# Scores of causal attention by pairs of heads, each in its own 64-row half of TensorE

### What is the reference?

```python
h = _rmsnorm(x, ln1_w)                     # on a core: 16 images, 256 tokens, 64 channels
q = (h @ wq.T).reshape(Bx, Tx, 4, 16)      # four heads of 16
k = (h @ wk.T).reshape(Bx, Tx, 2, 16)      # two heads, each used twice
v = (h @ wv.T).reshape(Bx, Tx, 2, 16)
q = q * cos + _rotate_half(q) * sin
k = k * cos + _rotate_half(k) * sin
scores = jnp.einsum('bhtd,bhsd->bhts', q, k) / 4
scores = jnp.where(causal, scores, -1e30)
att = jax.nn.softmax(scores, axis=-1)
y = jnp.einsum('bhts,bhsd->bhtd', att, v)
```

### Which lines change?

For the even units alone, `scores` now issues a unit and the next one together. It first writes both masks, then the eight score matmuls in turn for the two heads. A matmul reads only the 64 rows in which its head lies: heads 0 and 1 are in rows 0 to 63, heads 2 and 3 in rows 64 to 127, and the other head's 32 rows of that half are still zeros. The order of the heads becomes 0, 2, 1, 3, so that the two heads of a pair are in different halves. The wait for the exponentials, and with it for a free bank, is now for unit n-2 and not n-3, counted from the first unit of the pair. Loads of the queries and the reads of the probabilities follow the new order; all other engines do the same work as before.

```diff
--- before.py
+++ after.py
@@ -1388,6 +1388,8 @@
     G = sb("g", [128, 64])
     GT_ROWS = [sb(f"gt_rows{k}", [128, 64]) for k in range(GROUPS)]
 
+    HEAD_ORDER = [0, 2, 1, 3]
+    PLACE = [HEAD_ORDER.index(head) for head in range(4)]
     pA, pB = banks[6:8]
     pS = [banks[0], banks[1], banks[5]]
     first_cos, first_sin = (pS[0], pS[1]), (pS[2], pB)
@@ -1436,8 +1438,8 @@
         sp.wait_ge(S["heads_cleared"], 64)
         for t in range(GROUPS):
             sp.wait_ge(S["qc_ready"], 2 * t + 2)
-            for h in range(4):
-                wait(sp, "scores_ready", 12 * (t - 1) + (9 + h))
+            for h in HEAD_ORDER:
+                wait(sp, "scores_ready", 12 * (t - 1) + (9 + PLACE[h]))
                 r = slice(32 * h, 32 * h + 32)
                 sp.dma_start(QH[h][r], QC[r]).then_inc(heads_loaded[h], 16)
             yield
@@ -1652,7 +1654,8 @@
 
         def scores(t, u, n):
 
-            part, head = divmod(n, 4)
+            part = n // 4
+            heads = HEAD_ORDER[n % 4:n % 4 + 2]
             if t == 0 and n == 0:
                 pe.wait_ge(S["prep_act"], 7)
                 pe.wait_ge(before["ht_ready"], GROUPS)
@@ -1661,27 +1664,29 @@
                 pe.wait_ge(before["second_scaled"], 4 * GROUPS)
             if n == 0:
                 pe.wait_ge(S["kr_ready"], 2 * t + 2)
-            wait(pe, "exp_ready", 12 * t + (n - 2))
+            wait(pe, "exp_ready", 12 * t + (n - 1))
+            for m in range(2):
+                dst = pS[(n + m) % 3]
+                if part == 0:
+                    nc.tensor.matmul(dst[:], ident_b[:], mask_b[:, 0, :], start=True, stop=False)
+                else:
+                    nc.tensor.matmul(diagonal(dst[:]), ident_b[:], diagonal(mask_b[:, 1, :]), start=True, stop=False)
             if part == 0:
-                nc.tensor.matmul(pS[n % 3][:], ident_b[:], mask_b[:, 0, :], start=True, stop=False)
-            else:
-                nc.tensor.matmul(diagonal(pS[n % 3][:]), ident_b[:], diagonal(mask_b[:, 1, :]), start=True, stop=False)
-            if part == 0:
-                pe.wait_ge(heads_loaded[head], 16 * (t + 1))
-            q, k = QH[head], KR[u % 2]
-            if part == 0:
-                for m in range(4):
-                    o = 256 * (m // 2)
-                    last = nc.tensor.matmul(pS[n % 3][:, 128 * m:128 * m + 128], q[:, m % 2, o:o + 128], k[m % 2][:, o:o + 128],
-                                            start=False, stop=(m == 3))
-            else:
-                o = 256 * (part - 1)
-                for i in range(2):
-                    for kb in range(2):
-                        m = 256 * i + 128 * kb
-                        last = nc.tensor.matmul(pS[n % 3][:, m:m + 128], q[:, i, o + 128:o + 256], k[i][:, o + 128 * kb:o + 128 * kb + 128],
-                                                start=False, stop=(i == 1 and kb == 1))
-            last.then_inc(S["scores_ready"], 1)
+                for head in heads:
+                    pe.wait_ge(heads_loaded[head], 16 * (t + 1))
+            k = KR[u % 2]
+            last = [None, None]
+            for b in range(4):
+                for m, head in enumerate(heads):
+                    r = slice(64 * (head // 2), 64 * (head // 2) + 64)
+                    if part == 0:
+                        i, queries, keys = b % 2, 256 * (b // 2), 256 * (b // 2)
+                    else:
+                        i, queries, keys = b // 2, 256 * (part - 1) + 128, 256 * (part - 1) + 128 * (b % 2)
+                    last[m] = nc.tensor.matmul(pS[(n + m) % 3][:, 128 * b:128 * b + 128], QH[head][r, i, queries:queries + 128],
+                                               k[i][r, keys:keys + 128], start=False, stop=(b == 3))
+            for m in range(2):
+                last[m].then_inc(S["scores_ready"], 1)
 
         def transpose_probs(t, n):
 
@@ -1714,7 +1719,7 @@
                     first, final = kb == 0, kb == 1
                 o = 128 * (2 * j + i)
                 for head in range(4):
-                    moving = PTS[(4 * (u % 2) + 4 * part + head) % 8][:, 128 * b:128 * b + 128]
+                    moving = PTS[(4 * (u % 2) + 4 * part + PLACE[head]) % 8][:, 128 * b:128 * b + 128]
                     last = nc.tensor.matmul(pYT[32 * head:32 * head + 32, o:o + 128], VT[u % 2][:, 2 * j + kb, 2 * i + head // 2, :],
                                             moving, start=first, stop=final)
             last.then_inc(S["pv_mm"], 1)
@@ -1822,7 +1827,7 @@
 
         def step(t, u):
             for n in range(12):
-                if has(t):
+                if has(t) and n % 2 == 0:
                     scores(t, u, n)
                 if n == 1 and has(t - 1):
                     values(t - 1, u + 1, 1)
```

### Where does the old version spend its time?

One profiled execution on the slowest core, in us unless ns is written; L12 is line 12 of the kernel. 1 busy time (PEld: TensorE's weight loads), 2 busy tenths in 40 slices (PEclk: granted clock), 3 DMA queues, 4 the chain that ended last, 5 costly groups with the idle time before them and its releaser, 6 DMA issues. The chain is left out here.

```text
span 536.4 us, 11581 instructions; the slowest of 8 cores (529.1 to 536.4 us)
## 1 busy us (share of the span) xinstructions
PE 466.0 (87%) x4212; PEld 283.9 (53%) x4212; DVE 370.3 (69%) x712; ACT 298.9 (56%) x706; POOL 286.1 (53%) x264
## 2 busy tenths in 40 slices
PE   1699999999997987487998999998878799999997
PEld 1354555555553445367877788787523244444443
DVE  1645889888989895967795876976475654544453
ACT  2476677766834663546685596686552533443442
POOL 0058797797622332665454463756391744466550
PEclk9999999999999998867998999999888999999999
DMA  8990052350000006501130030168002246667600
GB/s 219 345 314 2 2 158 55 106 159 1 2 2 2 1 1 143 180 17 25 31 89 2 12 70 2 41 134 171 4 0 72 60 101 123 142 132 148 131 20 21
DMA packets 18951, 43.41 MB, mean 81 GB/s; under 512 B 6992, under 2 KB 7248, under 8 KB 17872
## 3 DMA queue, kind: packets, MB, share of 16 engines
q1 hardware_dynamic: 18896, 42.68, 31.3%
HBM read 37.30 MB, written 1.18 MB: 72 GB/s over the span
## 5 line engine op out<-in xcount | busy, mean ns | idle before, releaser
L2317 PE MATMUL bank<-h,d_wsb 64*128 64x512 f32 x176 | 89.1, 633 | 10.2 <-DVE d_hidden L2375 7.3
L2272 ACT ACTIVATE d_silu<-bank 128x512 f32<-128x512 f32 x88 | 52.4, 597 | 78.5 <-PE bank L2318 73.9
L1455 POOL TENSOR_TENSOR c_pr<-c_pr,c_rsum 128x512 f32<-128x512 f32 x48 | 50.3, 1049 | 57.0 <-DVE c_rsum L1913 56.7
L1568 ACT ACTIVATE c_pr<-bank,c_mx 128x128 f32<-128x128 f32 (+1 forms) x128 | 52.5, 428 | 35.6 <-DVE c_mx L1906 35.5
L2318 PE MATMUL bank<-d_gate_slots,d_wsb 64*128 64x512 f32 x128 | 65.9, 634 | 0.0
L2375 DVE TENSOR_TENSOR d_more_hidden<-d_silu,bank 128x512 f32<-128x512 f32 x56 | 38.4, 686 | 37.2 <-ACT d_silu L2272 37.0
L681 DVE TENSOR_TENSOR a_prod<-bank,a_q 128x512 f32<-128x512 f32 x64 | 43.9, 685 | 24.7 <-PE bank L589 23.9
L2317 PEld LDWEIGHTS bank<-h,d_wsb 64*128 64x128 f32 x176 | 29.8, 189 | 45.2 <-issue 17.9
L437 ACT ACTIVATE a_wbc<-bank 128x512 f32<-128x512 f32 x64 | 34.6, 594 | 33.5 <-PE bank L611 33.5
L2250 POOL TENSOR_TENSOR d_gate_slots<-h,d_gate_slots 128x512 f32<-128x512 f32 x32 | 41.4, 1303 | 13.6 <-DMA d_gate_slots<-gate_lines 13.6
L1906 DVE TENSOR_REDUCE c_mx<-bank 128x2 f32<-128x512 f32 (+1 forms) x48 | 32.5, 681 | 18.1 <-PE bank L1682 13.7
(11 more groups left out here) (245 smaller groups left out, 1143.5 us busy)
## 6 DMA issues: line engine op xcount, KB each, us to landing
a_x<-in_x SPq DMA_DIRECT2D x4, 2048.0 KB, 13.7
d_gate_slots<-gate_lines SPq DMA_DIRECT2D x16, 512.0 KB, 9.0
a_early<-in_x SPq DMA_DIRECT2D x3, 2048.0 KB, 28.3
d_gate_slots<-gate_lines SPq DMA_DIRECT2D x16, 252.0 KB
a_early<-in_x SPq DMA_DIRECT2D x4, 512.0 KB, 10.6
c_qh<-in_cc SPq DMA_DIRECT2D x4, 512.0 KB, 10.8
c_qh<-c_qc SPq DMA_DIRECT2D x16, 128.0 KB, 2.3
h<-c_ft SPq DMA_DIRECT2D x16, 128.0 KB, 2.4
```

Of the source, the lines that this page charges most:

```text
L1455: nc.gpsimd.tensor_tensor(p, p, each(RSUM[n % 4][:, 0:segments], 512 // segments), ALU.mult).then_inc(S["probs_ready"], 1)
L1568: last = nc.scalar.activation(PR[n % 4][:, o], pS[n % 3][:, o], ACT.Exp, bias=MX[n % 3][:, b:b + 1], accum_out=SUM[n % 4][:, b:b + 1])
L2272: nc.scalar.activation(SG[k][:], pH1[own(t, n)][:], ACT.Silu).then_inc(S["silu_ready"], 1)
L2317: nc.tensor.matmul(pH1[own(t, n)][:], wsb[gate_rows, cols], F2[u][gate_rows, :], start=True, stop=True)
```

### What were the times without the change?

| | |
|---|---|
| time, three runs | 538.93 us median (536.84 to 539.66) |
| profiled execution, slowest core | span 536.4 us (the eight cores 529.1 to 536.4) |
| TensorE matmul, busy | 466.0 us (87%) |
| TensorE weight load, busy | 283.9 us (53%) |
| VectorE, ScalarE, GpSimd busy | 370.3, 298.9, 286.1 us |
| granted TensorE clock, mean of this core | 0.959 |
| chain that ended last | TensorE 21% of the span, VectorE 5%, no other over 3% |

### Faster or slower?

Run time went up by 1.3%.

The changed kernel takes 546.87 us, the kernel before 539.29 us in the same comparison; the ratio is 1.013, with a 95% interval of 1.0075 to 1.0185. Both times are medians of four runs of which one was slow; the ratio is that of the three fast ones on either side. The overlap of the two halves came, but the attention did not get shorter, and the expert layers behind it got longer on five of the eight cores, the slowest one among them.

The account below looks back on a forecast made before the run. The prediction took TensorE to bound the causal attention: paired scores save it 6 us a group, 24 us in all, of which later pair starts leave 2.5 x 4 = 10 us, giving 529.5 us, between 520 and 540.

Parts of the forecast that it names:

- the 10 us that the attention was to gain: Attention: 26 us a group, a gain of 2.5 x 4 = 10 us, nearly all moving the experts and the end forward.
- That TensorE sets the pace of the attention: Causal attention: TensorE sets the pace, busy 28.92 us of 30 in the middle, against VectorE 23.70 and ScalarE 18.32.
- The prediction's discount, from 24 to 10 us: Attention: TensorE saves 24 us in all, but only 10 us reach the end, as each pair starts exponentials later.
- the loop through the banks: Attention score banks: pair with masks about 2.0 us, maximum 0.7, exponentials 1.0 to 1.5; 23 to 24 us a group.
- That the halves overlap, loads included,: Attention scores: two heads' 64-row matmuls and weight loads run side by side, as in the expert layers.
- gain of 1.0 us a pair: Attention scores: a pair of units takes about 1.1 us in place of 2.1, saving TensorE 6 us a group.
- That a pair's later start leaves 2.5 us of gain a group: Attention: a pair needs two of three score banks, delaying exponentials; groups still take 26 us, gaining 2.5 us each.
- The rival named: Attention: later starts delay VectorE and ScalarE, pairs cost about 5 us, groups 30 us, total 544 us; slower by over 0.5%: 0.16.
- The chances: Whole kernel: 0.70 for faster by over 0.5%, 0.14 for within 0.5%, 0.16 for slower by over 0.5%.
- Six pairs at 3.7 to 4.3 us: Attention: the loop's time for each pair, said to make 23 to 24 us a group.
- the two weight loads read as those of the two halves: Expert layers: loads at 420.73 us (0.18 us) and 420.84 taken as showing that both halves' weight loads overlap.

### Why was the prediction wrong?

**The main cause.** The time that the change costs is TensorE's clock behind the attention. On the slowest core the expert layers and what leads to them, from the last maximum on, took 164.8 us in place of 157.8, with 32.1 us of it at the lower clock level in place of 13.7, and nothing in their code differed. With idle matmuls put in there, and nothing else changed but the waits that guard their banks, that stretch was 154.9 to 156.5 us on every core and the kernel took 538.96 us, 1.0001 times the kernel before. This step was missing from the prediction altogether: it took the tail as fixed and moved it forward by the 10 us that the attention was to gain, and the attention gained nothing (125.6 us against 125.9 on one core, 126.8 against 125.8 on the slowest).

What sets the clock off is known in part. Before it fell, from 365 to 377 us, TensorE of the slowest core was busy 7.3 us of 12, where it had been 9.5 (3.4 us of those 12 already at the lower level, where a matmul takes longer). The Trainium skill says in "TensorE: Matmul & The Clock Gate", section "HAM oscillation — how this bites in real kernels", that a TensorE that waits between bursts is throttled again and starts the next burst slow; the trace agrees, as the filled stretches kept a granted clock of 1.00 where the unfilled ones had 0.50 and 0.66. But idling does not tell the cores apart: from 364 to 376 us cores 2 and 6 of the changed kernel were both busy 7.0 us of 12, and behind it they had 12.7 and 25.5 us at the lower level. Nor is the smaller score work needed for it: with pairs of full rows, which overlap nothing, two cores still took 163.3 and 164.8 us for the stretch, while with half of the score work left out in the old order seven of eight took 153.4 to 156.1 us. Why the lower level then lasts 3.4 us on one core and 13.7 on another with the same program stays open.

**That TensorE sets the pace of the attention** held for at most about half of it. Leaving out half of the score work, some 24 us of it, in the old order shortened the attention by about 7 us (125.8 to 118.3 us) and the kernel to 531.22 us. In each of the four groups there is a stretch, 59.1 us of the 125.8 in all, that took the same time, to 0.02 us, in the kernel before, in the changed one and in that with half of the score work; in the first of them VectorE was busy 15.2 us of 16.7. TensorE's 28.92 us of 30, with ends that are modelled, did not mean that each microsecond saved is one gained. The prediction's discount, from 24 to 10 us, had about the right size for that, but by luck: it was drawn from the loop through the banks, and not from stretches in which scores do not matter.

**That the halves overlap, loads included,** was right in its mechanism: the sixteen score instructions of a pair take 1.16 us where those of two units took 2.1. Its gain of 1.0 us a pair was too large. From the first mask to the next work a pair takes 1.40 us (0.31 and 1.09) where two units took 2.0 to 2.1 (0.11 and 0.89 or 0.99 each), so 0.6 to 0.7 us a pair and some 16 us in all (an estimate from these gaps), not 24. The difference is the price of 64-row work among 128-row work: with 64 rows but one unit at a time, the scores began 0.1 us later behind their mask and the transposition 0.2 us later behind them, and the kernel took 550.96 us. The Trainium skill, "TensorEngine Tiling (Array Packing)", section "Key Properties", has it that a change of the tiling mode drains the engine; these gaps of 0.1 and 0.2 us agree.

**That a pair's later start leaves 2.5 us of gain a group** failed, and this is where the expected 10 us went. The loop of exponentials, pair and maximum was put at 3.7 to 4.3 us and taken as short enough, as if its engines stood ready at each turn. Measured, the attention is 125.6 us on a core where it was 125.9. The sum behind that near zero: the order by pairs and of the heads, with full rows, made it 132.2 us, 8.7 us above a core of before with the same clock; of that, waiting one unit longer alone makes about 2.5 us, and the rest is left to two units issued back to back in front of the transpositions, or to the order of the heads; the overlap then gives 5 to 8 us back. In the trace TensorE newly waits 16.8 us for ScalarE ahead of the masks, while ScalarE waits for the maximum of the same pair, 2.58 us in the pair looked at.

**The rival named,** longer groups and 544 us, came near the time by another road: the groups did not grow, the tail did. The chances had no share for a clock that answers to TensorE's own idling.

**Three readings were off** without deciding the outcome. The groups were said to last 28.6 us; the stage of 125.8 us makes 31.5 us a group, so that the rival's 30 us would have been shorter than what was there. Six pairs at 3.7 to 4.3 us are 22.2 to 25.8 us, not 23 to 24. And the two weight loads read as those of the two halves, at 420.73 and 420.84 us, belong to the two instructions of one matmul; the load of the other half is this one, kernel before, core 3, so that the reading holds all the same:

```profile
420.83 0.19 PEld L2317 LDWEIGHTS bank<-h,d_wsb 64*128 64x128 f32 x1
```

### What carries over to other kernels?

Before counting a saving on the busiest engine, look for stretches in which another engine keeps the time: here they were 59.1 of 125.8 us, and comparing the same stretch in two kernels finds them. A new order of TensorE's work can cost clock in the stage behind, so compare the granted clock of every core there, as the slowest sets the time. Packing two small matmuls here needed two of three banks at once, and the order by pairs, with its order of heads, cost 8.7 us, so price the loop with the engines' queues in it, and try the order with the old matmuls and the small matmuls in the old order apart. Mind also the price of going back and forth between 128-row and 64-row work, 0.1 us in front and 0.1 to 0.2 us behind here.

### What did the runs show that was not expected?

- From the attention on, half clock comes in stretches of 3.4 to 13.7 us, and the same program gives different ones to different cores in one run: 6.1 us to 32.1 us in the tail of the changed kernel.
- Attention and tail react apart: the kernel with one later wait had only 0 to 4.3 us of half clock in the attention, but 17.9 to 19.6 us in the tail of four cores, which then took 157.8 to 159.4 us.
- Matmuls of no use held the clock at 1.00 and paid for themselves where TensorE waited anyway (538.96 against 546.87 us), and cost 4 us and more where they stood in a loop (a stage of 131.1 us against 124.7 to 127.0).
